# The norms' guard as a tensor_reduce maximum on VectorE, and the split rows' low part made by GpSimd

### What does this kernel compute?

```python
x = layernorm(x + mixer(x))              # scan over the tokens
for i in range(6):                       # x = shift_tokens(x) before each part
    qkv = x @ Wqkv[i];  q, k, v = split(qkv, 3, -1)       # 16 heads of 64
    q = q / maximum(norm(q, axis=-1), 1e-12) * q_scale[i]
    k = k / maximum(norm(k, axis=-1), 1e-12) * k_scale[i]
    q, k = rotary(q), rotary(k)          # t*cos + rotate_half(t)*sin, with scales
    x = local_attention(q, k, v) @ Wo[i] + x              # windows of 32, looks one back
    x = gated_ffn(x) + x
x = layernorm(x + full_attention(x));  x = layernorm(x + relu2_ffn(x))
```

### Which lines change?

norm2 gets a last axis of two: at index 0 the sum of squares, at index 1 the floor, written once by a memset. The guard, before a tensor_scalar maximum in place on 128x16, becomes a tensor_reduce maximum over these pairs into a new tile guarded2, which the logarithm reads. The subtraction that makes xs_low leaves VectorE's queue, where it stood between two sums of squares, and enters GpSimd's, between add_sine of chunk 1 and add_sine of chunk 0; for slot 0 it stands after the first four weight splits.

```diff
--- before.py
+++ after.py
@@ -94,7 +94,7 @@
         x_in, normal, scaled_x = sb("x_in", [P, T]), sb("normal", [P, 1 + T]), sb("scaled_x", [P, 1 + T])
         xs_high, xs_low = sb("xs_high", [P, 2, P], F32R), sb("xs_low", [P, 2, P], F32R)
         products, qk, square = sb("products", [P, 4, 2, CHUNK]), sb("qk", [P, 4, CHUNK]), sb("square", [P, 4, CHUNK])
-        norm2, rnorm = sb("norm2", [P, 2, 4, 8]), sb("rnorm", [P, 2, 4, 8])
+        norm2, guarded2, rnorm = sb("norm2", [P, 2, 4, 8, 2]), sb("guarded2", [P, 2, 4, 8]), sb("rnorm", [P, 2, 4, 8])
         qT, kT = sb("qT", [P, PAIRS, P]), sb("kT", [P, PAIRS, W + T])
         v, v_block = sb("v", [P, 2, INNER]), sb("v_block", [P, 2, WINDOWS, INNER])
         top, probs = sb("top", [P, 2, H]), sb("probs", [P, 2, 2 * CHUNK])
@@ -152,7 +152,7 @@
         D = {n: sem("d_" + n) for n in "start cols consts last stored".split()}
         qks_in, tail_in, v_in = ([sem(f"d_{n}{k}") for k in range(2)] for n in ("qks", "tail", "v"))
         S = {n: sem(n) for n in (
-            "set_up constants_done decayed gamma_done m_mm drive_done scanned m_mixed ln_mean ln_cent ln_sq ln_var ln_logged ln_rstd xa_ready x_in_done "
+            "set_up floor_done constants_done decayed gamma_done m_mm drive_done scanned m_mixed ln_mean ln_cent ln_sq ln_var ln_logged ln_rstd xa_ready x_in_done "
             "split_high split_low table_done scored top_done subtracted exp_done total_done rtotal_done "
             "o_scaled attended centered squared_c var_done var_logged rstd_done normed shift_kept bias_done gates_done values_done gelu_done gated_done down_done out_done "
             "a_mixed a_normed both_logged a_rms a_scaled "
@@ -757,7 +757,7 @@
                     act.wait_ge(guarded[which], s + 1)
                     for c in (2 * which, 2 * which + 1):
                         after(act, scaled[c], s - 1)
-                    nc.scalar.activation(rnorm[:, s % 2, two, :], norm2[:, s % 2, two, :], ACT.Ln).then_inc(logged[which], 1)
+                    nc.scalar.activation(rnorm[:, s % 2, two, :], guarded2[:, s % 2, two, :], ACT.Ln).then_inc(logged[which], 1)
                     act.wait_ge(logged[which], s + 1)
                     nc.scalar.activation(rnorm[:, s % 2, two, :], rnorm[:, s % 2, two, :], ACT.Exp, scale=-0.5).then_inc(rnorm_done[which], 1)
 
@@ -995,6 +995,7 @@
             def _(dve):
 
                 def set_up():
+                    nc.vector.memset(norm2[:, :, :, :, 1:2], NORM_MIN ** 2).then_inc(S["floor_done"], 1)
                     nc.vector.memset(pair_ones[:, :], 0.0).then_inc(S["constants_done"], 1)
                     dve.wait_ge(S["constants_done"], 1)
                     for z in range(2):
@@ -1012,10 +1013,6 @@
                     dve.wait_ge(S["gamma_done"], 1)
                     nc.vector.scalar_tensor_tensor(out=gamma[:, :], in0=g(0), scalar=1.0, in1=gamma[:, :], op0=ALU.add, op1=ALU.mult).then_inc(S["gamma_done"], 1)
                     nc.vector.tensor_scalar(rest[:, :], cols[:, COL_L1 + 1:COL_L1 + 3], -1.0, 1.0, ALU.mult, ALU.add).then_inc(S["gamma_done"], 1)
-
-                def split_x(s):
-                    dve.wait_ge(S["split_high"], s + 1)
-                    nc.vector.tensor_tensor(xs_low[:, s % 2, :], xa[:, tile_of(s % TILES)], xs_high[:, s % 2, :].bitcast(F32), ALU.subtract).then_inc(S["split_low"], 1)
 
                 def mixer_normal(t):
                     dve.wait_ge(S["ln_rstd"], t + 1)
@@ -1056,7 +1053,6 @@
                     mixture(3)
                     mixer_normal(0)
                     center(2)
-                    split_x(0)
                     center(3)
                     mixer_normal(1)
 
@@ -1073,12 +1069,14 @@
                 def sum_squares(s, c):
                     dve.wait_ge(squared[c], s + 1)
                     after(dve, rnorm_done[c // 2], s - 1)
-                    nc.vector.tensor_reduce(norm2[:, s % 2, c, :], heads(square[:, c, :]), AX_X, ALU.add).then_inc(norm2_done[c // 2], 1)
+                    nc.vector.tensor_reduce(norm2[:, s % 2, c, :, 0], heads(square[:, c, :]), AX_X, ALU.add).then_inc(norm2_done[c // 2], 1)
 
                 def guard_norms(s, which):
                     two = slice(2 * which, 2 * which + 2)
                     dve.wait_ge(norm2_done[which], 2 * s + 2)
-                    nc.vector.tensor_scalar(norm2[:, s % 2, two, :], norm2[:, s % 2, two, :], NORM_MIN ** 2, None, ALU.max).then_inc(guarded[which], 1)
+                    if s == 0:
+                        dve.wait_ge(S["floor_done"], 1)
+                    nc.vector.tensor_reduce(guarded2[:, s % 2, two, :], norm2[:, s % 2, two, :, :], AX_X, ALU.max).then_inc(guarded[which], 1)
 
                 def tops(s):
                     dve.wait_ge(S["scored"], s + 1)
@@ -1293,7 +1291,6 @@
                     in_last(key_mix, p - 4)
                     at(add_attention, p - 3)
                     at(sum_squares, p - 1, 0)
-                    but_first(split_x, p)
                     at(sum_squares, p - 1, 1)
                     at(guard_norms, p - 1, 0)
                     at(sum_weights, p - 2)
@@ -1353,6 +1350,10 @@
                     if 0 <= s < SLOTS - 1 and s % TILES == TILES - 1:
                         split_weights(s // TILES + 1, c)
 
+                def split_x(s):
+                    pool.wait_ge(S["split_high"], s + 1)
+                    nc.gpsimd.tensor_tensor(xs_low[:, s % 2, :], xa[:, tile_of(s % TILES)], xs_high[:, s % 2, :].bitcast(F32), ALU.subtract).then_inc(S["split_low"], 1)
+
                 def rotary_table(s):
                     i = s // TILES
                     pool.wait_ge(qks_in[i % 2], 16 * (i // 2) + 16)
@@ -1391,6 +1392,7 @@
                 set_up()
                 for c in (2, 3, 0, 1):
                     split_weights(0, c)
+                split_x(0)
                 rotary_table(0)
                 split_weights(0, 4)
                 add_sine(0, 2)
@@ -1403,6 +1405,7 @@
                     at(scale_heads, p - 1, 2)
                     at(scale_heads, p - 1, 3)
                     at(add_sine, p - 1, 1)
+                    but_first(split_x, p)
                     at(add_sine, p - 1, 0)
                     split_next(p - 1, 3)
                     at(scale_heads, p - 1, 0)
```

### Where does the old version spend its time?

How to read it: one execution, slowest core, us unless ns; L and a number is a source line. 1 busy time by engine, 2 the same in 40 slices (tenths; PEclk the granted TensorE clock), 3 DMA queues, 4 the chain that set the end, 5 groups by cost and what they waited for, 6 DMA issues and landing times. The chain is left out here.

```text
span 528.1 us, 20021 instructions; the slowest of 8 cores (522.7 to 528.1 us)
## 1 busy us (share of the span) xinstructions
PE 487.5 (92%) x7966; PEld 417.8 (79%) x7966; DVE 419.8 (79%) x720; ACT 426.1 (81%) x918; POOL 308.3 (58%) x288
## 2 busy tenths in 40 slices
PE   4758999999999999999999999999999898989995
PEld 1546888999979998899998999889899777755554
DVE  3876899999999989999999999999899654443343
ACT  3455699888988888988898888988787776599995
POOL 6565687855787659776578765787556100006640
PEclk9967999999999999999999999999999999999999
DMA  7937324533445433463433544436332300000000
GB/s 172 210 80 167 98 80 101 125 96 108 74 113 139 112 98 74 113 153 96 106 84 98 153 106 103 78 95 151 87 111 73 97 3 1 1 1 2 0 2 10
DMA packets 28283, 47.14 MB, mean 89 GB/s; under 512 B 5152, under 2 KB 7072, under 8 KB 28192
## 3 DMA queue, kind: packets, MB, share of 16 engines
q1 hardware_dynamic: 28192, 45.87, 35.1%
HBM read 20.29 MB, written 0.13 MB: 39 GB/s over the span
## 5 line engine op out<-in xcount | busy, mean ns | idle before, releaser
L1376 POOL TENSOR_TENSOR qk<-qk,rnorm 128x512 f32<-128x512 f32 x96 | 98.5, 1046 | 92.1 <-ACT rnorm L762 92.1
L1370 POOL TENSOR_TENSOR qk<-products 128x512 f32<-128x512 f32 x96 | 122.2, 1284 | 12.4 <-DVE products L1070 12.3
L1070 DVE TENSOR_TENSOR products<-ps_gg,table 128x1024 f32<-128x1024 f32 x71 | 84.5, 1215 | 0.0
L711 ACT ACT_TABLE_LOAD x53 | 68.0, 1283 | 1.7 <-PEq L1488 0.7
L1389 POOL TENSOR_TENSOR v_block<-v_block 128x514 f32<-128x514 f32 x21 | 24.3, 1157 | 72.4 <-ACT v_block L886 71.3
L1076 DVE TENSOR_REDUCE norm<-square 128x8 f32<-128x512 f32 x96 | 65.0, 678 | 1.4 <-ACT square L753 0.6
L1350 POOL TENSOR_TENSOR w_split<-raw,w_split 128x512 fp32r<-128x512 f32 x36 | 46.1, 1286 | 13.8 <-ACT w_split L735 13.8
L332 PE MATMUL ps_gg<-w_split,xs_high 128*128 128x512 f32 (+1 forms) x139 | 50.0, 360 | 3.7 <-issue 3.2
L334 PE MATMUL ps_gg<-w_split,xs_low 128*128 128x512 f32 (+1 forms) x139 | 45.5, 327 | 2.3 <-issue 2.3
L753 ACT ACTIVATE square<-ps_gg 128x512 f32<-128x512 f32 x71 | 42.3, 595 | 6.2 <-PE ps_gg L334 6.0
L419 PE MATMUL ps_s<-v_block,pT 128*32 128x128 f32 (+1 forms) x1824 | 47.3, 257 | 0.0
(11 more groups left out here) (245 smaller groups left out, 1272.9 us busy)
## 6 DMA issues: line engine op xcount, KB each, us to landing
v_block<-v SPq DMA_DIRECT2D x144, 128.0 KB, 2.4
raw<-in_wqkv SPq DMA_DIRECT2D x42, 256.0 KB, 5.0
tail<-in_tail SPq DMA_DIRECT2D x24, 272.0 KB, 5.0
v_block<-v SPq DMA_DIRECT2D x84, 64.0 KB, 2.0
v_block<-v_block SPq DMA_DIRECT2D x2, 512.0 KB, 10.8
qks<-in_qks SPq DMA_DIRECT2D x6, 128.0 KB, 6.6
tail<-in_last SPq DMA_DIRECT2D x4, 176.0 KB, 3.6
rope<-in_rope SPq DMA_DIRECT2D x1, 512.0 KB, 8.1
```

The costliest lines, as they stand in the source:

```text
L711: nc.scalar.preload_act_table_set(name)
L1070: nc.vector.tensor_tensor(products[:, c, :, :].rearrange("p k (h e) -> p k h e", e=E), heads(bank_of(s, c)).unsqueeze(1).to_broadcast([P, ...
L1370: nc.gpsimd.tensor_tensor(split(qk[:, c, :]), split(products[:, c, 0, :]), split(products[:, c, 1, :])[:, :, ::-1, :], ALU.add).then_inc(a ...
L1376: nc.gpsimd.tensor_tensor(part, part, rnorm[:, s % 2, c, :].unsqueeze(2).to_broadcast([P, 8, E]), ALU.mult).then_inc(scaled[c], 1)
```

### What were the times without the change?

| what | value |
|---|---|
| time, median of 3 runs | 528.5 us (527.51 to 529.17) |
| the profiled execution's own time | 530.07 us |
| its span on the slowest core | 528.1 us (cores 522.7 to 528.1) |
| TensorE matmuls busy | 487.5 us, 92% |
| VectorE (DVE) busy | 419.8 us, 79% |
| ScalarE (ACT) busy | 426.1 us, 81% |
| GpSimd (POOL) busy | 308.3 us, 58% |
| mean granted TensorE clock | 0.982 |

### What was expected?

The prediction took VectorE and TensorE to share the limit. Of about 17 us saved on VectorE it let about a third through, with GpSimd's added work mostly hidden: 528.5 - 6 = 522.5 us, range 516.5 to 527.5.

### What happened to the run time?

About level: a run takes 0.34% less time than it did.

The kernel with the change takes 526.3 us (median of 20 runs, 525.2 to 528.23) against 528.5 us (20 runs, 526.93 to 530.81); the ratio is 0.9966, 95% interval 0.9953 to 0.9979. By the ratio it is faster by 0.34%, or 1.8 us (the two medians lie 2.2 us apart), where 6 us were forecast. In one execution each of two kernels further down (564.10 and 549.64 us) the cores of one die ran at a granted clock of 0.88 to 0.95 instead of about 0.98, and these two are left out of the medians and ratios.

A forecast was written before the change was run, and what follows sets the result against it.

The forecast's parts named there:

- VectorE saves 17 us: Across the six layers: guard as reduction wins 7 to 8 us, with the low part's subtraction gone about 17 us.
- the low part on GpSimd is mostly hidden: GpSimd's added 128x128 subtractions, 0.47 us each, about 11 us in all, mostly vanish in its 81.9 us waiting for inverse norms.
- a third of VectorE's time comes through: Through the six layers, TensorE being close to full, about a third of VectorE's 17 us shortens the kernel: 6 us.
- The rival of the prediction: At layer starts GpSimd's queue waits for the high part, TensorE for the turned heads; end 531 us; slower 0.07.

### Why the direction was right and the size wrong

The change gained 0.34% (1.8 us) where 6 us were forecast. A round is here the pipeline's step for one tile of 128 tokens, four to a layer; the layer has four kinds, the round at its start, the one after, the third and the fourth.

- **That VectorE saves 17 us: right.** The guard went from 15.8 to 8.1 us over 44 instructions and the low part's 9.5 us left VectorE, 17.2 us in all. The cause of the guard's stretches was read rightly too: as an elementwise maximum of 16 columns it took 160 to 1271 ns, and all 11 of 48 that took over 250 ns ended within 0.04 us of a GpSimd instruction; as a reduction it takes 171 to 189 ns beside the same GpSimd work. The Trainium skill, SBUF — State Buffer, section "Who interferes with whom", says that tensor_scalar can enter a mode that takes the port pair shared with GpSimd, that a tensor_tensor with both inputs in SBUF contends with GpSimd's reads, and that tensor_reduce never contends on this chip. The traces agree: the two elementwise forms were held (the subtraction of 128 columns, two inputs in SBUF, took 281 ns at least and up to 1340 ns with the guard alone changed), the reduction was not.
- **That the low part on GpSimd is mostly hidden: wrong, and the step that made the size wrong.** The sum put it at nothing, because GpSimd idled 81.9 us in waiting for the norms and this was counted as room. But the subtraction carries a wait with it, 27.2 us in all for the high part (ScalarE's copy of the rows, from which the low part is made), and what stands behind it in the queue comes later. At each layer's start the weight split of chunk 3 (the fourth of the projection's six column chunks) stands behind it, and TensorE waits 0.76 us for its result. **This is the main cause of the small gain**: with that one split moved ahead of the wait, everything else as in the change, the ratio to the kernel before is 0.9883 instead of 0.9966, a gain of 6.2 us instead of 1.8, and the mean round at the layer's start falls from 16.79 to 15.88 us. TensorE's gap stands in all forty such rounds with the change and in none with the split ahead. With the subtraction back on VectorE it is missing in 37 of forty, and in the other three the scales of the layer came 3.0 to 4.1 us late.
- **That a third of VectorE's time comes through: wrong as a mechanism.** It was a rate for the whole kernel, taken from two engines that both looked full. TensorE paces the rounds, and the third and fourth round of a layer had nearly no gap that VectorE made: they stayed at 15.8 and 16.1 to 16.2 us in every kernel. With 12.2 us of work put back on VectorE in those and in the round after a layer's start, the ratio went only from 0.9966 to 0.9979, 0.7 us instead of 4. The other two kinds of rounds did have gaps, and only there did the savings count: the round after a layer's start became 0.72 us shorter, and with the guard alone the round at the start 0.31 us.
- **The rival of the prediction, GpSimd's queue waiting for the high part and TensorE standing at the layer's start, did happen**, but through the split weights of chunk 3, where the prediction named the heads to be turned; its 531 us did not come, since the gains of the guard and of the round after outweigh it.
- **What each part brings.** The reduction guard alone measured 0.9952 (0.9934 to 0.9971), the low part on GpSimd alone 1.0000 (0.9979 to 1.0021). The low part's move wins 0.67 us in the round after a layer's start and loses 0.75 us in the round at it, five times each. So the guard carries the measured gain; the move, in the place that it was given, carries none that can be measured.
- **The two hold-ups stood in for each other.** Before the change TensorE waited, in each round after a layer's start, either 0.72 to 0.77 us for the rotation behind a held guard (29 of 40) or 0.37 to 0.42 us for the held low part (11 of 40). With the guard alone changed it waited for the low part and the round stayed at 16.60 us; with the low part moved it waited for neither.
- **That 522.5 us was named is luck, not a success of the sum.** The kernel with the better order takes 0.9883 of 528.5, that is 522.3 us (523.1 by the medians), and its gain is about a third of the 17.2 us saved. It gets there by closing gaps of TensorE, about 0.7 us in each of two rounds, and not because a third of VectorE's time came through.

Open: whether the guard's gain and the move's gain add up exactly, since the intervals overlap; and how much of the guard's gain hangs on late loads of the scales, since the round at the layer's start won 0.2 us where the load was on time and 0.5 us in the median.

### What carries over to other kernels?

Where an engine paces a pipeline, cut the pipeline into its kinds of rounds and look for the pacing engine's gaps in each; work taken off another engine is worth what it takes out of such a gap and next to nothing elsewhere. A gap can have a second cause right behind the one that the trace names, so that taking away the first brings nothing. Work that moves to an idle engine takes its wait with it: put ahead of the wait everything that is ready and that someone soon needs. A tiny elementwise instruction whose mean is twice its median (360 and 175 ns here) can be one that GpSimd holds up; look whether its long ones end with GpSimd's instruction.

### What did the runs show of the hardware?

- In this kernel a reduction over pairs replaces an elementwise maximum at nearly the same length (186 against 175 ns in the median) and was not once held in 48 (longest 189 ns), while the maximum took up to 1271 ns for 16 columns when it was held.
- The low part's subtraction was held too. When the guard alone was changed, its mean rose from 433 to 547 ns on the slowest cores (over all eight cores it was 282 to 438 ns before and 504 to 565 then): a hold-up taken from one instruction partly came back in another that reads two SBUF tiles beside GpSimd.
- The small load of the scales at a layer's start (128 KB) kept GpSimd waiting 4.7 us in one execution and 1.0 us in another at the same place, and the round with the 4.7 us took 19.69 us where the other took 16.79, more than the whole change wins.
